# A graph-attention and expert kernel: one mask block of each batch moved to GpSimd, group combining to VectorE

**Trace summary.** How to read it: one execution, slowest core, us unless ns; L and a number is a source line. 1 busy time by engine, 2 the same in 40 slices (tenths; PEclk the granted TensorE clock), 3 DMA queues, 4 the chain that set the end, 5 groups by cost and what they waited for, 6 DMA issues and landing times.

```text
span 384.5 us, 5874 instructions; the slowest of 8 cores (374.0 to 384.5 us)
## 1 busy us (share of the span) xinstructions
PE 349.0 (91%) x2063; PEld 286.2 (74%) x2063; DVE 328.2 (85%) x603; ACT 260.7 (68%) x472; POOL 56.9 (15%) x89
## 2 busy tenths in 40 slices
PE   0499999839999879999989899999999999999994
PEld 0496799838899658886745688888888888887782
DVE  3677789999999999999878799869989988998862
ACT  1259286878787688889258376848787876888741
POOL 1526024530000002020410920000000000000000
PEclk9999999969888888888888888899999999999999
DMA  7944600001100013840452579996999998999901
GB/s 205 300 153 23 75 3 2 0 2 27 15 14 15 14 15 87 234 175 0 149 180 83 165 240 299 314 296 172 310 330 300 316 301 282 312 311 316 330 4 61
DMA packets 18644, 61.81 MB, mean 161 GB/s; under 512 B 4257, under 2 KB 6321, under 8 KB 18610
## 3 DMA queue, kind: packets, MB, share of 16 engines
q1 hardware_dynamic: 16498, 60.86, 50.7%
q0 software_dynamic: 2112, 0.52, 2.4%
HBM read 62.41 MB, written 0.54 MB: 164 GB/s over the span
## 4 chain that ended last, share of the span: by engine, by line
PE 41%; DVE 34%; DMA 14%; issue 5%; ACT 4%; POOL 1%; SPq 0%; DVEq 0%; POOLq 0%
DMA w_raw<-ffn_w 12%; PE bank L1309 8%; PE bank L1259 6%; PE bank L1260 6%; PE bank L1261 6%; DVE up_lo L636 5%; DVE uvf L534 4%; DVE uvr L557 4%; PE bank L1324 3%; DVE mask L572 3%; DVE dn_lo L639 3%; PE bank L1517 3%; DVE uv L564 3%; DMA xall<-x 2%; DVE mask L577 2%
## 5 line engine op out<-in xcount | busy, mean ns | idle before, releaser
L636 DVE TENSOR_TENSOR up_lo<-w_raw,up_hi 128x1024 fp32r<-128x1024 f32 x62 | 78.2, 1264 | 12.9 <-ACT up_hi L1102 12.4
L1102 ACT CAST up_hi<-w_raw 128x1024 fp32r<-128x1024 f32 x64 | 67.5, 1055 | 24.2 <-DMA w_raw<-ffn_w 21.7
L1086 ACT ACTIVATE mask<-s_bc,s_big 128x256 fp8e5<-128x256 f32 x160 | 67.9, 499 | 11.5 <-PE bank L1309 11.4
L1309 PE MATMUL bank<-uv,mask 128*128 128x198 bf16 x512 | 62.9, 278 | 11.1 <-DVE mask L577 8.1
L1309 PEld LDWEIGHTS bank<-uv,mask 128*128 128x128 fp8e5 x512 | 52.8, 109 | 23.8 <-issue 8.5
L1259 PE MATMUL bank<-up_hi,Xe_hi 128*128 128x512 f32 x128 | 52.6, 411 | 2.0 <-DVE Xe_lo L751 1.2
L1261 PE MATMUL bank<-up_hi,Xe_lo 128*128 128x512 f32 x128 | 51.5, 402 | 0.0
L1260 PE MATMUL bank<-up_lo,Xe_hi 128*128 128x512 f32 x128 | 51.5, 402 | 0.0
L1103 ACT CAST dn_hi<-w_raw 128x512 fp32r<-128x512 f32 x64 | 39.8, 622 | 0.0
L639 DVE TENSOR_TENSOR dn_lo<-w_raw,dn_hi 128x512 fp32r<-128x512 f32 x56 | 38.3, 683 | 0.0
L1285 PE MATMUL bank<-ws_hi,xT_hi 128*128 128x256 f32 x128 | 37.8, 295 | 0.0
(11 more groups left out here) (197 smaller groups left out, 670.9 us busy)
## 6 DMA issues: line engine op xcount, KB each, us to landing
w_raw<-ffn_w SPq DMA_DIRECT2D x64, 768.0 KB, 6.7
xall<-x SPq DMA_DIRECT2D x3, 1024.0 KB, 14.5
s_bc<-s_rows SPq DMA_DIRECT2D x16, 128.0 KB, 3.6
xall<-x SPq DMA_DIRECT2D x2, 512.0 KB, 5.4
w_seqT<-W_seqT SPq DMA_DIRECT2D x1, 1024.0 KB, 11.6
w_seq<-W_seq SPq DMA_DIRECT2D x1, 1024.0 KB, 18.1
w_out<-W_out SPq DMA_DIRECT2D x1, 1024.0 KB
adj<-adjT POOLq DMA_DIRECT2D x4, 128.0 KB, 7.5
```

Source lines behind the costliest of these rows:

```text
L636: nc.vector.tensor_tensor(ul, raw_at(u)[:, 0:WUP], uh.bitcast(F32), ALU.subtract).then_inc(up_lo_ok, 1)
L1086: last = nc.scalar.activation(mask[:, n % RING, k, :], s1_bc[:, h % S1_RING, :], ACT.Relu, scale=BIG, bias=s2_big[:, BJ * b + k, h:h + 1], ...
L1102: nc.scalar.copy(uh, raw_at(u)[:, 0:WUP]).then_inc(up_hi_ok, 1)
L1309: last = mm(bank[h % 2][:, t * PARTS * Q2:(t + 1) * PARTS * Q2], mask[:, n % RING, k, t * P:(t + 1) * P], uv[:, j, h, :], start=(j == 0 an ...
```

**Old kernel.**

| what | value |
|---|---|
| time, median of 3 runs (lowest to highest) | 384.98 us (384.56 to 385.83) |
| the profiled execution: its time, span of its slowest core | 386.31 us, 384.5 us |
| spans of the 8 cores | 374.0 to 384.5 us |
| busy in that span: TensorE / VectorE / ScalarE / GpSimd | 349.0 / 328.2 / 260.7 / 56.9 us |
| chain that ended last: TensorE / VectorE / DMA | 41% / 34% / 14% |

**Computes.**

```python
# x: 2048 x 512, adj: 2048 x 2048 of 0 and 1, H = 16 heads of DH = 32
seq = (layernorm(x) @ W_seq).reshape(N, H, DH)
score1 = einsum('nhd,d->hn', seq, a1); score2 = einsum('nhd,d->hn', seq, a2)
scores = leaky_relu(score1[:, :, None] + score2[:, None, :], 0.2)
attn = softmax(scores + (1 - adj) * -65500.0, axis=-1)
hidden = einsum('hij,jhd->ihd', attn, seq).reshape(N, 512) @ W_out + b_out
x = x + elu(hidden)
# then a layer of 8 experts, the best 2 for each row:
x = x + sum_e gate_e(x) * (silu(xn @ W1_e.T) * (xn @ W2_e.T)) @ W3_e.T
```

**Modification.** GpSimd makes block `BJ - CMP[n]` of every batch, with the same compare as VectorE; VectorE keeps one compare in every second batch and none in the others, and its AND waits for GpSimd's block too. GpSimd begins with the blocks of batches 0 to 3 between its value splits of units 4 to 7. The combining of groups 1 and 2 is taken from GpSimd and is done by VectorE, as for group 0, after batches 38 and 54.

```diff
-        COMBINE = {NB * HG - 1 + 7: 0}
-        FINISH = {NB * HG * (g + 1) - 1 + 12: g for g in range(1, NG - 1)}
+        COMBINE = {NB * HG * (g + 1) - 1 + 7: g for g in range(NG - 1)}
...
 # VectorE, masks(n)
                 dve.wait_ge(relu_ready, n + 1)
-                for k in range(BJ - CMP[n], BJ):
+                for k in range(BJ - CMP[n] + 1, BJ):
                     nc.vector.tensor_scalar(mask[:, n % RING, k, :].bitcast(U8), s1_bc[:, h % S1_RING, :],
                                             s2_neg[:, BJ * b + k, h:h + 1], float(ONE8),
                                             ALU.is_gt, ALU.mult).then_inc(cmp_ready, 1)
-                dve.wait_ge(cmp_ready, sum(CMP[:n + 1]))
+                if CMP[n] > 1:
+                    dve.wait_ge(cmp_ready, sum(CMP[:n + 1]) - (n + 1))
+                dve.wait_ge(cmp_pool, n + 1)
...
 # VectorE, take_sums(h)
-                if h >= 2 * HG and h % HG == 0:
-                    dve.wait_ge(comb_pool, C_POOL * (h // HG - 1))
...
-            def finish(g):
-                dve.wait_ge(comb_pool, C_POOL * g)
-                nc.vector.reciprocal(rden[:], av[:, g % 2, :, :, DH]).then_inc(comb, 1)
-                dve.wait_ge(comb, C_ALL + g)
-                divide(g, av[:, g % 2], slice(0, HG))
...
 # GpSimd
-            def combine(g):
...
+            def own_block(n):
+                h, b = n // NB, n % NB
+                k = BJ - CMP[n]
+                if b == 0:
+                    pool.wait_ge(s1_in[h % S1_RING], 16 * (h // S1_RING + 1))
+                if n >= RING:
+                    pool.wait_ge(batch_done, n - RING + 1)
+                nc.gpsimd.tensor_scalar(mask[:, n % RING, k, :].bitcast(U8), s1_bc[:, h % S1_RING, :],
+                                        s2_neg[:, BJ * b + k, h:h + 1], float(ONE8),
+                                        ALU.is_gt, ALU.mult).then_inc(cmp_pool, 1)
 
             for n in range(UPH):
                 ts, hs = unit(n)
                 pool.wait_ge(rest_ready, n + 1)
                 nc.gpsimd.tensor_tensor(part(2, ts, hs), uvr[:, n % 2], cut_off(uvr[:, n % 2]),
                                         ALU.subtract).then_inc(low_ready, 1)
+                if n >= LEAD:
+                    own_block(n - LEAD)
+            for n in range(UPH - LEAD, SLOTS):
+                own_block(n)
...
-            for g in range(1, NG - 1):
-                combine(g)
```

More of the change, by code:

```diff
@@ L284, in build @@
         av_free = sem("av_free")
-        comb_pool = sem("comb_pool")
+        cmp_pool = sem("cmp_pool")
         comb = sem("comb")
@@ L341, in build @@
         C_ALL = 6
-        C_POOL = 5
         XN_ALL = 2 * RT + 4
@@ L602, in divide @@
                                         ALU.mult).then_inc(hid_ok, 1)
-            def finish(g):
-                dve.wait_ge(comb_pool, C_POOL * g)
-                nc.vector.reciprocal(rden[:], av[:, g % 2, :, :, DH]).then_inc(comb, 1)
-                dve.wait_ge(comb, C_ALL + g)
-                divide(g, av[:, g % 2], slice(0, HG))
+            COMBINED = [0]
             def combine(g, hs):
-                n = 0 if g == 0 else C_ALL + NG - 2 + (C_ALL if hs.start > 0 else 0)
+                n = COMBINED[0]
+                COMBINED[0] += C_ALL
                 heads = hs.stop - hs.start
@@ L875, in _ @@
                     combine(COMBINE[n], slice(0, HG))
-                if n in FINISH:
-                    finish(FINISH[n])
                 if n == SLOTS - NB:
```

**Effect.** Change in run time: -0.9%.

The changed kernel takes 381.16 us (median of 10 runs, 379.95 to 382.74), the kernel before 384.65 us on the same chip: a ratio of 0.991, 95% interval 0.9884 to 0.9937, so about 3.5 us faster. Measured once more, beside the later experiments, the ratio was 0.989 (0.9854 to 0.9926).

The account below looks back on a forecast made before the run. TensorE was taken as the bound for most of the mask stage, VectorE only around 120 to 140 us. Of 1.5 to 7 us VectorE time, about 2.5 returned, less some 0.5: about 2 us less, 383.0 us, between 380.4 and 386.2.

Parts of the forecast that it names:

- VectorE's balance: Mask stage, 80 to 190 us: 64 compares of 346 ns leave VectorE, two group combinings come; roughly 22 us less, 3.5 more.
- TensorE's idle time as the bound: Mask stage: TensorE's only gap, 2.8 us at 120 to 140 us, plus small edge gaps, allows some 4 us at most.
- What TensorE waits for: At 120 to 140 us TensorE asks for a mask every 1.3 us; earlier savings help only as lead in seven masks.
- GpSimd's compare of 0.4 to 0.7 us: GpSimd's new compare in each batch, with one tensor input instead of two, was estimated at 0.4 to 0.7 us.
- The prediction's way to a slower kernel: GpSimd's compare nearer 1 us, contention costing VectorE over 0.35 us a batch, masks late: 387 us; chance of slower 0.24.
- 0.1 to 0.3 us lost by VectorE in each batch: Contention with GpSimd's compare costs VectorE this in each batch, leaving 0.05 to 0.25 of the 0.35 us saved.
- Four GpSimd blocks made ahead of the stage: Ahead of the mask stage, four GpSimd blocks slow the value splits there by some 0.5 us.
- The combining of two groups on VectorE: Groups 1 and 2, about 1.7 us each on VectorE, fall where TensorE is the bound, within the masks' lead.
- The end of the stage: What the mask stage gains passes to the end, as the weight loads wait for its last batch.

**Why the time fell by 3.5 us, and what the prediction had right.**

The prediction was 383.0 us, in a range of 380.4 to 386.2; measured were 381.16 against 384.65 us. The direction held, and the mechanism in outline: VectorE's stream in the mask stage is the limit where TensorE has gaps, and GpSimd takes part of the relief back. The sizes of both sides were wrong, and that the sum came near is in part luck.

The main cause: the compares moved out of VectorE's in-order stream, so that the sums of each head, which free a PSUM bank for TensorE, came sooner. On core 4, at full clock for most of the stage, TensorE's wait for sums fell from 7.0 to 3.7 us, and the last batch ran 3.5 us earlier. In a second execution of either kernel the wait was 7.5 us before and 3.7 after as the mean of eight cores, and the stage from first to last mask matmul 105.2 and 100.5 us. With only the combining moved and all compares left on VectorE, the kernel was 0.31% faster; with the compares moved as well, 0.9 to 1.1%.

- **VectorE's balance, "roughly 22 us less against 3.5 more".** As a count of the operations moved this held, but its busy time fell by 8.4 us only, since those left were slowed.
- **TensorE's idle time as the bound: "some 4 us at most can be had".** This step failed; it is the term that was most mis-sized. With GpSimd's mask block left out altogether, so that no engine made it, the kernel took 368.8 us, 15.1 us (3.9%) less than before by the ratio, of which the combining is worth about 1.2. The bound came from one core, which in that execution was granted 0.81 of TensorE's clock: a slower TensorE hides VectorE. On four cores at 0.81 TensorE waited for VectorE for 4.0 to 4.2 us between the first and the last mask matmul, on the other four of the same execution for 8.7 to 9.7. Even that is not the whole bound, as the end of the stage was left out of the sum: of the gain with the block left out, 8.8 us were between the first and the last mask matmul (105.2 to 96.4 us, mean of the cores) and 3.4 us between the last and the first expert matmul (23.6 to 20.2). The first mask matmul came 1.4 us earlier; the rest is not placed.
- **What TensorE waits for.** The prediction took it to be masks, of which a ring of seven buffers can hold a lead. This missed: of 8.6 us of waiting for VectorE on core 4, 7.0 were for sums, for which a lead in masks doesn't count. With GpSimd's blocks only from batch 20 on, the kernel took 379.3 us, as with all of them (379.6) within the noise.
- **GpSimd's compare of 0.4 to 0.7 us.** It took 1.14 us at the least and 1.32 in the mean. The prediction's way to a slower kernel, a compare of nearer 1 us, so came true in its first half. Its second half, over 0.35 us of VectorE's time lost in each batch, did not.
- **"0.1 to 0.3 us lost by VectorE in each batch" to GpSimd's work beside it.** This held, near the lower end: with the compares on GpSimd into a tile that nobody reads, VectorE was busy for 8.0 us more than without them, 0.12 us a batch, and the kernel was 7.6 us slower. Another 3.3 us went when VectorE's AND had to wait for GpSimd's block (3.7 us of waits in the trace of core 4); the intervals of these two runs only just part.
- **Four GpSimd blocks made ahead of the stage, at 0.5 us.** They cost VectorE more: two of its value splits beside them took 2.75 and 2.72 us where they had taken 1.82. The first mask matmul came 0.3 us late on core 4 and batches 8 to 19 came 1.0 us late; without any GpSimd block up to batch 19 they were not late.
- **The combining of two groups on VectorE, at no cost within the masks' lead.** Moved alone it made the mask stage 2.1 us longer (107.3 against 105.2 us) but the way from the last mask matmul to the first expert matmul 2.8 us shorter.
- **The end of the stage.** The prediction had the weight loads wait for the last batch. In the trace the load that ScalarE waits for there goes out when VectorE has ended its first weight split, behind its last mask. In the kernel before that was 0.8 to 2.5 us ahead of the last mask matmul, and ScalarE waited for 3.0 to 5.6 us; with the combining alone moved 1.8 to 5.2 us ahead, and at most 3.0 us of waiting; with the block left out 6.3 to 8.0 us ahead, and none. That the earlier division of the third group lets VectorE get there sooner is argued from the order of the work, not shown.

In sum, of about 15 us that the compares and the combining were worth, 7.6 went to VectorE's slower operations, 3.3 to waiting, and some 4 were left. Two errors, a gain bounded too low and a GpSimd compare taken too short, lay on opposite sides, so by luck the total came out nearer than either. The clock is not the cause: in a second execution of the kernel before, all cores had mean clocks of 0.96 to 0.98, and it took 383.4 us.

The Trainium skill (SBUF — State Buffer, section Who interferes with whom) has VectorE operations with two SBUF inputs contend with GpSimd operations that read SBUF. The trace agrees: ANDs and value splits were slowed (422 to 520 and 1284 to 1517 ns), sums from PSUM were not (564 and 560 ns). The Trainium skill (SBUF — State Buffer, section SBUF: two separate sides) has the later one blocked for the whole instruction. The trace differs: GpSimd's compare runs for 1.14 us, and an AND that began 0.12 us into it took 0.62 us instead of 0.42.

**What to carry to other kernels.**

Before bounding a gain by TensorE's idle time, look at a core at full clock, and at which operation of the busy engine ends each wait: an in-order engine holds up buffers with everything ahead of the operation that frees them. In this kernel VectorE takes the sums of a head only after the masks of six further batches; whether taking them sooner would win the same without GpSimd was not run. Work handed from VectorE to GpSimd is worth what VectorE's stream gains by it less what GpSimd's work costs there; here, of 15 us, about half was lost so and another fifth to waiting, and moving only the blocks from batch 20 on kept the gain within the noise. An experiment that leaves the work out altogether shows at once how much there is to win.

**What the runs showed of the hardware.**

GpSimd's compare of 128x256 elements takes 3.3 times as long as VectorE's (1.14 against 0.347 us). The Trainium skill (GPSIMD Engine Reference, its opening) gives VectorE as roughly 2 times faster in elementwise arithmetic; for this operation the trace has more.

Its cost to VectorE's masks comes in one step. The timeline of the changed kernel, core 4, has three of GpSimd's compares back to back and what VectorE did meanwhile:

```profile
157.69 3.50 POOL L1014 TENSOR_SCALAR mask<-s_bc,s_neg 128x256 uint8<-128x256 f32 x3
157.81 0.62 DVE L577 TENSOR_TENSOR mask<-mask,adj 128x256 int32<-128x256 int32 x1
158.36 0.34 DVE L570 TENSOR_SCALAR mask<-s_bc,s_neg 128x256 uint8<-128x256 f32 x1
159.05 0.62 DVE L577 TENSOR_TENSOR mask<-mask,adj 128x256 int32<-128x256 int32 x1 [0.35 <-POOL mask L1014]
160.17 0.62 DVE L577 TENSOR_TENSOR mask<-mask,adj 128x256 int32<-128x256 int32 x1 [0.50 <-POOL mask L1014]
```

Each AND is longer by 0.20 us than the 0.42 it takes alone, and a VectorE compare in the middle of a GpSimd compare isn't slowed at all. Of the 64 ANDs on this core 40 took 0.41 to 0.43 us, 37 of them beside a GpSimd compare too; the 22 that took 0.50 to 0.62 all began 0.12 to 0.36 us behind the start of one. So an AND is held for a short part of GpSimd's operation. VectorE's compare has one tensor input from SBUF, and is slowed too when it meets that part: durations (smallest, median, largest, in ns) on core 4 with the block left out, and then in the changed kernel:

```profile
L570 DVE TENSOR_SCALAR mask<-s_bc,s_neg x32: 341/347/1978, 79.0 to 166.5; 128x256 uint8<-128x256 f32 x32
```

```profile
L570 DVE TENSOR_SCALAR mask<-s_bc,s_neg x32: 337/529/1385, 84.0 to 178.4; 128x256 uint8<-128x256 f32 x32
```

VectorE slows GpSimd in turn where long operations meet. Beside the value rests (L555, the subtraction in a value split), GpSimd's compare takes 2.11 us instead of 1.14, and VectorE's rest 2.72 (timeline of the changed kernel, core 4, GpSimd and then VectorE):

```profile
78.68 2.11 POOL L1014 TENSOR_SCALAR mask<-s_bc,s_neg 128x256 uint8<-128x256 f32 x1
80.76 1.89 POOL L1021 TENSOR_TENSOR uv<-uvr 128x1024 bf16<-128x1024 f32 x1
82.63 2.36 POOL L1014 TENSOR_SCALAR mask<-s_bc,s_neg 128x256 uint8<-128x256 f32 x1
```

```profile
73.97 1.82 DVE L555 TENSOR_TENSOR uvr<-uvf 128x1024 f32<-128x1024 f32 x1
...
81.01 2.72 DVE L555 TENSOR_TENSOR uvr<-uvf 128x1024 f32<-128x1024 f32 x1
```
